# Sources and targets put in order beside a weighted sum: 16-bit products with four columns, started 48 steps later

### What is the reference?

```python
# layer 1 (weighted mean)
msg = node[src] * edge_attr[:, None]                     # 100000 x 256
agg = segment_sum(msg, dst, num_segments=N) / deg[:, None]
...
# layer 3 (attention), twice
e = leaky_relu(alpha_s[src] + alpha_d[dst], SLOPE)
m = segment_max(e, dst)
w = exp(e - m[dst])
alpha = w / segment_sum(w, dst)[dst]
out = segment_sum(xW[src] * alpha[:, :, None], dst) + bias
```

### What was edited?

The values go as 16-bit numbers: each is split into its multiple of 128 (below 8192) and its remainder, so four columns are multiplied where there were two of 32 bits, and the matrix that moves them is 16-bit too. The moving products of group s run in step s + 48 instead of step s. VectorE builds their matrix two steps ahead of the product, where it was built in the same step after the add. Instead of one read of the results after the last step, VectorE takes them over in seven portions of 28 groups, adding the two parts of each value and writing it over the old one. The four result buffers are used in turn.

```diff
--- before.py
+++ after.py
@@ -776,6 +776,11 @@
 HOTS = 4
 
 
+
+LATE = STEPS - SUPERS
+MOVED = 28
+
+
 def aggregate(nc, mem, name, table, at, degree=False, weigh=False, edge_rows=None, keys=None,
               order=False):
 
@@ -803,11 +808,14 @@
             key_loaded = [ph.sem(f"key_loaded{u}") for u in range(4)]
             ranked = ph.sem("ranked")
         if order:
-            carried = ph.sb("carried", [P, NT, 2])
-            moves = ph.sb("moves", [P, 2, GROUP * P])
+
+            carried = ph.sb("carried", [P, NT, 4], BF16)
+            part = [ph.sb(f"part{u}", [P, NT], I32) for u in range(2)]
+            moves = ph.sb("moves", [P, 2, GROUP * P], BF16)
+            whole_again = ph.sb("whole_again", [P, MOVED * GROUP, 2])
             moved_ps = [ph.psum(f"moved_ps{u}", [P, 512]) for u in range(4)]
-            ranks_ready, moves_ready, moved = (
-                ph.sem(n) for n in ("ranks_ready", "moves_ready", "moved"))
+            parted, carried_ready, moves_ready, moved, joined, taken = (
+                ph.sem(n) for n in ("parted", "carried_ready", "moves_ready", "moved", "joined", "taken"))
         block = ph.block()
 
         def relay(engine, arrivals):
@@ -901,12 +909,17 @@
                                     rows[:, bass.ds(first + k, 1), :].rearrange("p a c -> p (a c)"),
                                     start=(k == 0), stop=(k == GROUP - 1))
                 ins.then_inc(products, 1)
-                if order and j < SUPERS:
-                    pe.wait_ge(moves_ready, j + 1)
+                if order and j >= LATE:
+                    s = j - LATE
+                    pe.wait_ge(moves_ready, s + 1)
+                    if s == 0:
+                        pe.wait_ge(carried_ready, 4)
+                    if s % MOVED == 0 and s // MOVED >= 4:
+                        pe.wait_ge(taken, 2 * (s // MOVED - 3))
                     for k in range(GROUP):
-                        n = j * GROUP + k
-                        ins = pe.matmul(moved_ps[n // 256][:, cols(n % 256, 2)], moves[:, j % 2, cols(k, P)],
-                                        carried[:, n, :], start=True, stop=True)
+                        n = s * GROUP + k
+                        ins = pe.matmul(moved_ps[s // MOVED % 4][:, cols(n % (MOVED * GROUP), 4)],
+                                        moves[:, s % 2, cols(k, P)], carried[:, n, :], start=True, stop=True)
                     ins.then_inc(moved, 1)
 
         @block.vector
@@ -976,10 +989,32 @@
                     dve.wait_ge(moved, s - 1)
                 hot(moves[:, s % 2, :], at.rank[:, cols(s, GROUP)]).then_inc(moves_ready, 1)
 
-            if order:
-                dve.tensor_copy(carried[:, :, 0], at.row).then_inc(ranks_ready, 1)
-                dve.tensor_copy(carried[:, :, 1], at.dst).then_inc(ranks_ready, 1)
-                dve.wait_ge(ranks_ready, 2)
+            def carry():
+                for u, (value, get) in enumerate(((at.row, 0), (at.dst, 2))):
+                    if u == 1:
+                        dve.wait_ge(carried_ready, 2)
+                    dve.tensor_copy(part[0][:, :], value).then_inc(parted, 1)
+                    dve.wait_ge(parted, 3 * u + 1)
+                    dve.tensor_scalar(part[1][:, :], part[0][:, :], 8192 - P, None, ALU.bitwise_and).then_inc(parted, 1)
+                    dve.wait_ge(parted, 3 * u + 2)
+                    dve.tensor_copy(carried[:, :, get], part[1][:, :]).then_inc(carried_ready, 1)
+                    dve.tensor_scalar(part[0][:, :], part[0][:, :], P - 1, None, ALU.bitwise_and).then_inc(parted, 1)
+                    dve.wait_ge(parted, 3 * u + 3)
+                    dve.tensor_copy(carried[:, :, get + 1], part[0][:, :]).then_inc(carried_ready, 1)
+
+            def take(g):
+
+                n = MOVED * GROUP
+                parts = moved_ps[g % 4][:, 0:4 * n].rearrange("p (n c) -> p n c", c=4)
+                dve.wait_ge(moved, (g + 1) * MOVED)
+                if g > 0:
+                    dve.wait_ge(taken, 2 * g)
+                dve.tensor_reduce(whole_again[:, :, :], parts.rearrange("p n (v c) -> p n v c", c=2), AX.X, ALU.add
+                                  ).then_inc(joined, 1)
+                dve.wait_ge(joined, g + 1)
+                for x, out in enumerate((at.row, at.dst)):
+                    dve.tensor_copy(out[:, cols(g, n)], whole_again[:, :, x]).then_inc(taken, 1)
+
             if degree:
                 dve.memset(rows[:, :, D], 1.0).then_inc(filled, 1)
             if edge_rows is not None:
@@ -1001,15 +1036,14 @@
                     add(j)
                 if keys is not None and 0 <= j < SUPERS:
                     rank_of(j)
-                if order and 0 <= j < SUPERS:
-                    moves_of(j)
+                if order and j == 2:
+                    carry()
+                if order and j + 2 >= LATE and j + 2 - LATE < SUPERS:
+                    moves_of(j + 2 - LATE)
+                if order and j - 1 >= LATE and (j - LATE) % MOVED == 0:
+                    take((j - LATE) // MOVED - 1)
             if order:
-                dve.wait_ge(moved, SUPERS)
-                for u in range(4):
-                    n = min(256, NT - u * 256)
-                    pairs = moved_ps[u][:, 0:2 * n].rearrange("p (n c) -> p n c", c=2)
-                    dve.tensor_copy(at.row[:, cols(0, n, u * 256)], pairs[:, :, 0])
-                    dve.tensor_copy(at.dst[:, cols(0, n, u * 256)], pairs[:, :, 1])
+                take(SUPERS // MOVED - 1)
 
 
 BLOCKS = 7
```

### What does the profiler show before the change?

How to read it: one execution, slowest core, us unless ns; L and a number is a source line. 1 busy time by engine, 2 the same in 40 slices (tenths; PEclk the granted TensorE clock), 3 DMA queues, 4 the chain that set the end, 5 groups by cost and what they waited for, 6 DMA issues and landing times. The chain is left out here.

```text
span 10991.3 us, 148538 instructions
## 1 busy us (share of the span) xinstructions
PE 7786.6 (71%) x31618; PEld 5559.0 (51%) x31618; DVE 5118.0 (47%) x19209; ACT 2933.9 (27%) x8312; POOL 6319.4 (57%) x6501
## 2 busy tenths in 40 slices
PE   0860456687566787777577777785878888789996
PEld 0430344443344444666465656434557776567775
DVE  8346122310445211444422222587447777667776
ACT  0210000021000021000222212344347777445553
POOL 4777777776777777777564444102026655167662
PEclk8885678898778888889755556997989999889998
DMA  1320233344556444444322222100035444145443
GB/s 44 109 82 1 82 101 101 105 149 139 158 165 169 121 144 139 123 124 126 102 83 68 63 57 65 51 13 5 7 110 137 124 114 107 54 133 144 126 122 101
DMA packets 640721, 1090.36 MB, mean 99 GB/s; under 512 B 241840, under 2 KB 321744, under 8 KB 638992
## 3 DMA queue, kind: packets, MB, share of 16 engines
q0 software_dynamic: 275968, 646.67, 21.7%
q1 hardware_dynamic: 364048, 435.89, 12.9%
HBM read 863.36 MB, written 218.68 MB: 98 GB/s over the span
## 5 line engine op out<-in xcount | busy, mean ns | idle before, releaser
L900 PE MATMUL rel_sum_sums_ps<-rel_sum_rows,rel_sum_onehot 128*128 x5856 | 1798.1, 466 | 1413.6 <-ACTq L821 1209.1
L857 POOL DMA_INDIRECT rel_sum_rows<-rel_table,packed x2352 | 2356.2, 1002 | 753.8 <-issue 715.6
L900 PEld LDWEIGHTS rel_sum_sums_ps<-rel_sum_rows,rel_sum_onehot 128*128 128x128 f32 x5856 | 1317.6, 234 | 1804.8 <-issue 1583.7
L607 PE MATMUL rel_product_ps<-rel_w,rel_turned 128*128 128x512 f32 (+1 forms) x3000 | 1276.1, 583 | 297.5 <-DVE rel_out L629 152.8
L857 POOL DMA_INDIRECT mean_sum_rows<-table,packed x784 | 771.9, 985 | 803.1 <-SPq L824 515.9
L1945 POOL DMA_INDIRECT x_nodes<-rows,packed x784 | 777.2, 991 | 641.0 <-POOLq L74 237.8
L1945 POOL DMA_INDIRECT x_nodes<-head_rows,packed x784 | 773.2, 986 | 625.9 <-SPq L1937 310.1
L942 DVE TENSOR_TENSOR acc<-acc,rel_sum_sums_ps 128x256 f32 (+1 forms) x732 | 308.3, 421 | 1691.1 <-PE rel_sum_sums_ps L900 1690.6
L607 PEld LDWEIGHTS rel_product_ps<-rel_w,rel_turned 128*128 128x128 f32 x3000 | 590.9, 201 | 944.9 <-issue 630.6
L2021 PE MATMUL attend_sums_ps<-attend_weighed,attend_onehot 128*128 128x260 f32 (+1 forms) x3904 | 1028.6, 410 | 26.7 <-issue 17.4
L668 POOL DMA_INDIRECT slots<-packed,dst_bucket x784 | 779.2, 994 | 363.8 <-issue 250.5
(11 more groups left out here) (330 smaller groups left out, 12600.7 us busy)
## 6 DMA issues: line engine op xcount, KB each, us to landing
rel_table<-rel_out SPq DMA_DIRECT2D x600, 256.0 KB, 3.7
x_nodes<-key_rows SPq DMA_DIRECT2D x392, 256.0 KB, 3.6
rel_sum_key_row<-key_rows SPq DMA_DIRECT2D x196, 256.0 KB
rel_sum_rows<-rel_table,packed POOLq DMA_INDIRECT x2352
rel_sum_erow<-edge_rows SPq DMA_DIRECT2D x196, 132.0 KB
rel_edge_rows<-in_attr SPq DMA_DIRECT2D x98, 256.0 KB
slots<-packed,dst_bucket POOLq DMA_INDIRECT x784, 2.1
edge_rows<-rel_edge_rows,src_bucket POOLq DMA_INDIRECT x784
```

What stands on the lines that cost most here:

```text
L607: ins = pe.matmul(self.product_ps[c][:, 0:n], self.turned[u][:, cols(k, P)], self.w[:, k, c * 512:c * 512 + n], start=(k == 0), stop=(k == 1))
L857: pool.indirect_dma_start(rows[:, n % (DEEP * GROUP), 0:D], None, table, bass.IndirectOffsetOnAxis(at.packed[:, n, 0:1], 0)).then_inc(land ...
L900: ins = pe.matmul(sums_ps[j % 4][:, 0:width], onehot[:, j % HOTS, cols(k, P)], rows[:, bass.ds(first + k, 1), :].rearrange("p a c -> p (a ...
```

### How long did it take before?

| | |
|---|---|
| median of 3 runs | 11016.29 us (10983.42 to 11021.08) |
| the profiled execution | 10993.09 us, span 10991.3 us, mean granted TensorE clock 0.81 |
| TensorE matmul busy | 7786.6 us (71%) |
| TensorE weight load busy | 5559.0 us (51%) |
| GpSimd busy | 6319.4 us (57%) |
| VectorE busy | 5118.0 us (47%) |
| ScalarE busy | 2933.9 us (27%) |
| the weighted sum (`mean_sum`) | from about 5455 to 6951 us |

### What did the forecast say?

TensorE paced the weighted sum; afterwards gathers would bound it, near 1050 us, or about 1100 us if the clock stayed near 0.53. Weighing that in, 430 us less: 11016 - 430 = 10586 us, range 10540 to 10680.

### Faster or slower?

Faster: a run takes 4.2% less time than it did.

The changed kernel took 10544.65 us (median of four runs, 10538.69 to 10550.64) against 11005.15 us for the kernel before beside it: ratio 0.9583, 95% interval 0.9563 to 0.9603, 460 us less. The profiled execution has a span of 10538.5 us at a mean granted clock of 0.842 (before 10991.3 us and 0.810). From the first gather to the end of the last add the weighted sum took 1492 us before and 1027 us after. Up to the stage both traces need 5455 us; what follows it took 4040 us before and 4055 us after.

What follows compares the result with a forecast made beforehand.

Steps and rivals of the forecast that it cites:

- The main cause: Weighted sum: TensorE sets the pace, so GpSimd, busy 771.9 us, waits 515.9 us for ring buffers.
- That the gathers set the stage afterwards: Weighted sum: TensorE then needs about 935 us even at the low clock, so gathers become the limit, near 1050 us.
- as many gathers as in the last relational sum, 1054 us: Last relational sum as model of a gather-bound stage: gathers 808.1 us busy and 246.1 idle, 1054 us.
- What the moving still costs: Weighted sum, steps 48 to 243: of 585 us of moving passes and waiting, some 100 to 150 should stay.
- The clock as a fixed background: Weighted sum: granted clock 0.53, the lower level; TensorE's need summed at it as 815 + 120 = 935 us.
- a slower end of the stage: Last tiles of the weighted sum: if the clock stays near 0.53, late steps outlast their gathers, stage about 1100 us.
- The 3.3 us for a step's products: Weighted sum, TensorE: the sum's products in each step, 814.9 us / 244 = 3.3 us.
- The step was taken as 6.8 us: Weighted sum: the first 48 steps would fall from 6.8 us to the gathers' 5 us, 86 us off.
- the case that the prediction named for a slower end: Weighted sum: waits and passes both stay as dear, 86 us off, 144 us on, about 11075 us; slower by over 0.5% 0.01.
- The part behind the stage: Stages after the weighted sum: they get the same tables and should not move.

### Why was the prediction right, and which step of it was weak?

The prediction said: TensorE, slowed by the moving of sources and targets, keeps the gathers waiting; with the wait gone and the passes halved and narrower in bits, the gathers set the stage, near 1050 to 1066 us instead of 1496; 10586 us in all, 10540 to 10680. Measured: 10544.65 us, ratio 0.9583 (0.9563 to 0.9603), 5 us above the lower end of the range. The mechanism was the one forecast; what was missing in it is the clock.

**The main cause.** TensorE's step fell below the pace of the gathers, by less work and by a higher clock. In the kernel before, TensorE's clock stayed at its lower level (1.2 GHz) through the stage but for short rises, granted clock 0.53 in most of it and 0.57 over all. Products of 3.76 us, a pause of 1.22 and narrow passes of 1.87 overlap a little and made a step of 6.71 us, while its four gathers take 4 x 1.25 = 5.0 us, so GpSimd waited 515.9 us for buffers. The change took the pause and most of the passes away. At the lower level a step of it takes 3.7 us (6117.55 to 6121.27 us in its trace), some 900 us for the whole stage, and the clock rose to a mean of 0.79, often the upper level (2.4 GHz), where the same eight passes take 1.97 us. Either fits into the gathers' 5.0 us, and the wait for buffers is 4.6 us. Of the stage's 1492 us, 1027 are left. For the whole change the higher clock was thus not needed, by this estimate; no run held the clock down to show it.

That the clock alone moves the stage is shown by a run that saved nothing: with five unread products put into each pause of the old kernel, TensorE issued 980 products more, the clock in the stage rose from 0.57 to 0.87, and the kernel took 10633.0 us against 10990.7, ratio 0.967 (0.9649 to 0.9691).

**That the gathers set the stage afterwards: right.** The step from "as many gathers as in the last relational sum, 1054 us" was sound and a little high; GpSimd was busy 781 us here against 808 there, and the stage took 1027 us.

**What the moving still costs: mis-sized.** Of 585 us (345.0 of passes, 240.2 of waiting) 100 to 150 were to stay; 50.0 us of passes and no wait stayed. The clock isn't the reason: the four 16-bit passes of a step take 0.24 us at the upper level and 0.27 to 0.29 at the lower, where the eight 32-bit ones take 1.87. Half as many passes cost far less than half.

**The clock as a fixed background: the weak step.** The sum took the products at 815 us "even at the low clock", and the fear of a slower end of the stage (1100 us, "if the clock stays near 0.53") came from the same view; nothing in it asked what holds the clock there or whether the change lets go of it. The products took 630.6 us, and in the last quarter of the stage the clock was 0.84. The forecast did not hang on this, since at 3.7 us a step the whole change fits at the lower level too. For the parts of the change the view is plainly wrong. At the lower level the matrix built ahead alone leaves a step of 5.1 us and 16-bit operands alone one of 5.3 (both from the traces), and with the 48 steps without moving TensorE would need about 1175 and 1210 us, an estimate. Building the matrix two steps ahead alone gave 10542.16 us, ratio 0.9579 (0.9560 to 0.9597), the stage 1034 us with every 32-bit pass kept; 16-bit operands alone gave 10560.71 us, ratio 0.9596 (0.9577 to 0.9615), the stage 1058 us with the whole wait of 240.8 us kept. Their gains do not add: either is enough, because each let the clock rise (0.82 and 0.84).

**Small slips in the terms.** The 3.3 us for a step's products is a mean over all 244 steps, those at the upper level at the end of the stage included; in the steps with moving it is 3.76. The step was taken as 6.8 us and is 6.71.

**The delay of 48 steps: no gain of its own.** Without it the change took 10534.25 us in one run, the stage 1028 us. The delay alone in the old kernel took 11069.12 us in one run, the stage 1575 us. Its first 48 steps have no moving and are bound by the gathers, and 196 steps of 6.7 us follow; in the kernel before those came first, and the last 48 steps, without moving, were done in the 156 us from 6795 to 6951 us. That is the case that the prediction named for a slower end (waits and passes as dear as before, only moved), priced by it at 11075 us.

**The 460 us against the 430 forecast.** The stage was forecast at 1066 us and took 1027, which is 39 of the 41 us between 10586 and 10544.65. The part behind the stage, said not to move, took 15 us more in the one trace of each (4055 against 4040 us). In the eight traces, none of which changes anything there, it lies between 4042 and 4070 us, counted from the end of the last add, so those 15 us are within what traces differ by.

The Trainium skill (TensorE: Matmul & The Clock Gate, Part 1) says that the gate's default is half rate and that recent busy time of TensorE opens it. The runs agree that busy time opens it: 0.58 before the moving ended in the kernel before, 0.97 in the 15 us after, when TensorE ran without a pause. The same page (HAM oscillation) describes the loss by idle stretches more than twice as long as the 1.22 us here. The traces agree that long ones bring the clock down: after 5.55 us idle, and after 6.22 in the run with the unread products, the same eight passes took 3.77 us again. What kept it down here is something else. In a step of the kernel before TensorE was busy for 5.5 of 6.71 us; idle stretches of about 5 us before a product came only twelve times in the moving part (63.9 us together), and the kernel with only the matrix built ahead has thirteen (56.4 us) at a clock of 0.82. Why the clock came back there within a step or two and not in the old rhythm stays open.

### What carries over to other kernels?

Look at the granted clock of the stage before summing up work on TensorE: with one instruction at two lengths (3.76 and 1.97 us for the same eight passes), a sum at one clock misprices the parts of a change. Where a regular loop holds a stage at 0.53 though TensorE looks 77% busy (382.94 of 500 us), try the cheapest thing that closes its pause, such as making an operand a step or two ahead, before rewriting the arithmetic; the one-line reordering was worth as much as the whole change here. Gains of two such parts don't add once either lets the gathers set the pace. To price a step, take the distance from start to start in a timeline: for the kernel with the matrix built ahead, adding the lengths shown gave 5.6 us where the trace has 5.1.

### What did the runs show of the hardware that was not expected?

- A loop in which TensorE is busy for 5.5 of each 6.71 us stayed at a mean granted clock of 0.53 for some 1300 us (TensorE busy for 77 of 100 us), while steps with less work (the sum alone, 56.71 us busy of 100) ran at a mean of 0.74. Being busier did not mean being clocked higher.
- Unread work made a kernel faster: 980 products put into the pauses took 357.7 us off it (10990.7 to 10633.0), the same products beside the pauses 84.5 us (one run, 10906.17).
- The lengths at the two levels, from the traces: eight 32-bit passes of 256 columns 3.76 and 1.97 us; eight 32-bit passes of two columns 1.87 and 0.95 to 1.05 us; four 16-bit ones of four columns 0.27 and 0.24 us; five 16-bit products of 256 columns 1.27 and 0.71 us.
- What in the rhythm decides between the levels, the length of the pause, its period or the width of the passes, was not separated: with the pause kept and work added behind it the clock switched back and forth (mean 0.74); with the pause kept and 16-bit passes it was at 0.84; and with almost no pause (0.15 us) four steps in a row, 25 us, still ran at the lower level after a long idle time.
